# Query weights times key weights per head, ahead of the latents, in a Perceiver block

## What was changed

Per pair of heads, the turned query weights (`wqT`) are multiplied by the turned key weights (`wkT`), a contraction over the 64 numbers of a head, in three products of f16 halves; the product `wqk` is 128x256 for a head. The latents then meet `wqk` once per head, in three products where two stood. The order is now: key weights in 2 fills, query weights, one half of the value weights, four fills of `wqk`, the turned latents, the other value weights, 16 fills of `qq`: 26 in all. The constants come from the last column of `wqk` times the latents, 12 small matmuls into the latents' own fill, and the first batch's context rows are turned after the first latent scores.

```diff
-        T_WK, T_WQ, T_LT, T_WV, T_QT, T_QQ = 0, 4, 5, 6, 8, 16
+        T_WK, T_WQ, T_WP, T_LT, T_QQ = 0, 2, 4, 8, 10
+        T_WV = (3, 9)
...
-            for h in range(H):
-                e = T_WK + h // 4
...
-                for r in range(0, 128, DH):
-                    mm = pe.matmul(half(e, h // 2 % 2)[r:r + DH, h % 2 * 256:h % 2 * 256 + 256],
-                                   wkv_s[:, h * DH:h * DH + DH],
-                                   gt[:].rearrange("p t a -> p (t a)"), start=True, stop=True)
+            for p in range(HG):
+                e = T_WK + p // 4
...
+                mm = pe.matmul(half(e, p // 2 % 2)[:, p % 2 * 256:p % 2 * 256 + 256],
+                               wkv_s[:, p * 128:p * 128 + 128],
+                               gt[:].rearrange("p t a -> p (t a)"), start=True, stop=True)
...
+            for e in range(T_WP, T_LT):
+                pe.wait_ge(s["lo"], max(T_WQ + 1, e - 3))
+                for i in range(2):
+                    p = 2 * (e - T_WP) + i
+                    for k, m in ((0, 0), (0, 1), (1, 0)):
+                        for r in range(2):
+                            own = slice(64 * r, 64 * r + 64)
+                            mm = pe.matmul(half(e, r)[:, i * 256:i * 256 + 256],
+                                           wqT[own, k, p * 128:p * 128 + 128],
+                                           wkT[m][own, p * 256:p * 256 + 256], start=k + m == 0, stop=k == 1,
+                                           skip_group_check=True)
+                mm.then_inc(s["fill"], 1)
...
+            pe.wait_ge(s["hi"], T_LT + 1)
+            pe.wait_ge(s["c_used"], 4)
+            for b in range(B):
+                for k, m in ((0, 0), (0, 1), (1, 0)):
+                    mm = pe.matmul(half(T_LT, 1)[:, 32 * b:32 * b + 32], zlT[:, k, b, :],
+                                   cw[:, m, :, :].rearrange("p t h -> p (t h)"), start=k + m == 0, stop=k == 1,
+                                   skip_group_check=True)
+            mm.then_inc(s["c_done"], 1)
...
-            for h in range(H):
-                e = T_QT + h // 2
...
-                for k, m in ((0, 0), (0, 1), (1, 0)):
-                    for r in range(0, 128, DH):
-                        mm = pe.matmul(half(e, h % 2)[r:r + DH, :], w[k], latT[m], start=k + m == 0, stop=k == 1,
-                                       skip_group_check=True)
...
                 for t in range(2):
-                    for k in range(2):
-                        mm = pe.matmul(half(e, t), wk2[k][:, h, t, :], q2[:, h, :], start=(k == 0), stop=(k == 1))
+                    mm = three(half(e, t), wqk[0][:, h, t, :], wqk[1][:, h, t, :], latT[0], latT[1])
                 mm.then_inc(s["fill"], 1)
...
                 latent_step(0)
+                if first:
+
+                    pe.wait_ge(s["hi"], N_FILL)
                 latent_step(1)
-                if not first:
-                    if b >= 2:
-                        turn_shifts(b - 2)
-                    turn_pairs(b)
+                if first:
+
+                    pe.wait_ge(s["lo"], N_FILL - 1)
+                if b >= 2:
+                    turn_shifts(b - 2)
+                turn_pairs(b)
...
             pe.wait_ge(s["lo"], N_FILL - 2)
-            turn_pairs(0)
-
-            pe.wait_ge(s["c_used"], 2)
-            for b in range(B):
-                for h in range(H):
-                    c = (b * H + h) * 4
-                    mm = pe.matmul(ps[:, 2, c:c + 4], q2[:, h, b * 128:b * 128 + 128],
-                                   cw[:, h, :, :].rearrange("p k t -> p (k t)"), start=True, stop=True)
-            mm.then_inc(s["c_done"], 1)
-            pe.wait_ge(s["lo"], N_FILL)
...
-            after = {T_WQ: 0, T_WV + 1: 1, T_QT + 5: 2, T_QQ + 3: 3}
+            after = {T_WQ: 0, T_LT - 1: 1, T_QQ + 5: 2, T_QQ + 12: 3}
             for e in range(2, N_FILL):
                 low(e)
                 if e in after:
                     context_moments(after[e])
-            dve.wait_ge(s["c_done"], 1)
...
```

More of the change, by code:

```diff
@@ L103, in perceiver_block @@
         wkv_s = reg[:, 1024:3072]
-        wk2 = [w.rearrange("p (h t a) -> p h t a", h=H, t=2)
+        wqk = [w.rearrange("p (h t a) -> p h t a", h=H, t=2)
                for w in (reg[:, 3072:5120].bitcast(F16),
                          zcT[:].rearrange("p u a k -> p (u a k)")[:, 2 * INNER:6 * INNER])]
-        q2 = reg[:, 5120:9216].bitcast(F16).rearrange("p (h n) -> p h n", h=H)
-        wqt = zcT[:].rearrange("p u a k -> p (u a k)")[:, 0:2 * INNER].rearrange("p (a n) -> p a n", a=2)
+        wkT = [reg[:, 5120 + 1024 * k:6144 + 1024 * k].bitcast(F16) for k in range(2)]
+        wqT = zcT[:].rearrange("p u a k -> p (u a k)")[:, 0:2 * INNER].rearrange("p (a n) -> p a n", a=2)
         p32 = reg[:, 0:1024].rearrange("p (j n) -> p j n", j=2)
@@ L125, in perceiver_block @@
         wv = sb("wv", [128, 2, 2, H, DH + 1], F16)
-        cw = sb("cw", [128, H, 2, 2], F16)
+        cw = sb("cw", [128, 2, 2, H], F16)
         wo_s = sb("wo_s", [128, NJ, D], F32)
@@ L224, in prepared @@
             if e < T_WQ:
-                return wk2[part][:, 4 * e:4 * e + 4, :, :].rearrange("p h t a -> p (h t a)"), flat
+                return wkT[part][:, 1024 * e:1024 * e + 1024], flat
             if e == T_WQ:
-                return wqt[:, part, :], flat
-            if T_WV <= e < T_QT:
-                return wv[:, part, e - T_WV, :, 0:DH], src.rearrange("p k (h d) -> p (k h) d", h=8)
+                return wqT[:, part, :], flat
+            if e in T_WV:
+                return wv[:, part, T_WV.index(e), :, 0:DH], src.rearrange("p k (h d) -> p (k h) d", h=8)
             if e == T_LT:
@@ L232, in prepared @@
             if e < T_QQ:
-                k = 2 * (e - T_QT)
-                rows = slice(64 * part, 128)
-                return q2[rows, k:k + 2, :].rearrange("p h n -> p (h n)"), flat[rows]
+                h = 4 * (e - T_WP)
+                return (wqk[part][:, h:h + 4, :, :].rearrange("p (i k) t a -> p k i (t a)", k=2),
+                        src.rearrange("p k (i n) -> p k i n", i=2))
             h = e - T_QQ
@@ L268, in _ @@
             sp.wait_ge(s["slab_free"], B + 2)
-            sp.wait_ge(s["c_done"], 1)
+            sp.wait_ge(s["fill"], N_FILL)
             sp.dma_start(wide, w12).then_inc(s["w_in"], 16)
@@ L495, in _, with value_weights @@
             mm.then_inc(s["cnt_done"], 1)
-            pe.wait_ge(s["gt_done"], 1)
-            for h in range(H):
-                e = T_WK + h // 4
[L500 to L505, removed]
-                for r in range(0, 128, DH):
-                    mm = pe.matmul(half(e, h // 2 % 2)[r:r + DH, h % 2 * 256:h % 2 * 256 + 256],
-                                   wkv_s[:, h * DH:h * DH + DH],
-                                   gt[:].rearrange("p t a -> p (t a)"), start=True, stop=True)
-                if h % 4 == 3:
+            def value_weights(t):
+                e = T_WV[t]
+                for k in range(2):
+                    mm = pe.matmul(half(e, k), gt[:, t, :], wkv_s[:, INNER + k * 512:INNER + k * 512 + 512],
+                                   start=True, stop=True)
+                mm.then_inc(s["fill"], 1)
@@ L512, in _ @@
+            pe.wait_ge(s["gt_done"], 1)
+            for p in range(HG):
+                e = T_WK + p // 4
+                if p % 4 == 0:
+                    pe.wait_ge(s[f"wk_in{p // 4}"], 16)
+                mm = pe.matmul(half(e, p // 2 % 2)[:, p % 2 * 256:p % 2 * 256 + 256],
+                               wkv_s[:, p * 128:p * 128 + 128],
+                               gt[:].rearrange("p t a -> p (t a)"), start=True, stop=True)
+                if p % 4 == 3:
                     mm.then_inc(s["fill"], 1)
@@ L513, in _ @@
             pe.wait_ge(s["wq_in"], 16)
-            pe.wait_ge(s["lo"], T_WQ - 3)
-            for k in range(2):
-                mm = pe.matmul(half(T_WQ, k), gt[:, 1, :], wq_s[:, k * 512:k * 512 + 512], start=True, stop=True)
+            for p in range(HG):
+                mm = pe.matmul(half(T_WQ, p // 4)[:, p % 4 * 128:p % 4 * 128 + 128],
+                               wq_s[:, p * 128:p * 128 + 128], gt[:, 1, :], start=True, stop=True)
             mm.then_inc(s["fill"], 1)
+            pe.wait_ge(s["wv_in"], 16)
@@ L519, in _, with three @@
+            pe.wait_ge(s["meta_done"], 1)
+            pe.wait_ge(s["mb_done"], 1)
+            value_weights(0)
             number, before, pairs, pairs_before = counts(pe)
+            def three(dst, ah, al, bh, bl):
+                pe.matmul(dst, ah, bh, start=True, stop=False)
+                pe.matmul(dst, ah, bl, start=False, stop=False)
+                return pe.matmul(dst, al, bh, start=False, stop=True)
+            for e in range(T_WP, T_LT):
[9 more added lines that the diff above has]
+                                           skip_group_check=True)
+                mm.then_inc(s["fill"], 1)
@@ L526, in _ @@
```

(35 more changed lines are left out.)

## What the kernel has to compute

```python
ln_lat = layer_norm(latents, g2, b2)
q = ln_lat @ Wq
kv = jnp.concatenate([xn, ln_lat], axis=1) @ Wkv          # xn = layer_norm(context, g1, b1)
k, v = jnp.split(kv, 2, axis=-1)
...
weight = jnp.einsum('bhld,bhnd->bhln', q * scale, k * scale)
weight = jnp.where(full_mask[:, None, None, :], weight, neg)
weight = jax.nn.softmax(weight.astype(jnp.float32), axis=-1)
out = jnp.einsum('bhln,bhnd->bhld', weight, v) ... @ Wout
```

## Where the time went without the edit

| what | before |
|---|---|
| time, median of 3 runs | 301.91 us (300.62 to 305.48) |
| the profiled execution | 299.66 us, span 297.9 us |
| PE busy | 250.8 us, 84% of the span |
| DVE busy | 220.8 us, 74% |
| ACT busy | 135.2 us, 45% |
| POOL busy | 127.5 us, 43% |
| chain that ended last | PE 40%, DVE 25%, issue 14%, POOL 9% |

### Profiler output for the unedited kernel

One profiled execution on the slowest core, in us unless ns is written; L12 is line 12 of the kernel. 1 busy time (PEld: TensorE's weight loads), 2 busy tenths in 40 slices (PEclk: granted clock), 3 DMA queues, 4 the chain that ended last, 5 costly groups with the idle time before them and its releaser, 6 DMA issues.

```text
span 297.9 us, 7100 instructions
## 1 busy us (share of the span) xinstructions
PE 250.8 (84%) x2223; PEld 135.8 (46%) x2223; DVE 220.8 (74%) x384; ACT 135.2 (45%) x216; POOL 127.5 (43%) x202
## 2 busy tenths in 40 slices
PE   2999588777777799999999999999979786489994
PEld 1645233444434333556553554446346564343553
DVE  5699589889999886766666564755766888559984
ACT  1467576610202036556455545544544367225541
POOL 3718777842990016444344445444540300103641
PEclk9999987855555579999999999999999999659998
DMA  6500110034000001000000000000000000000000
GB/s 174 180 2 1 35 37 0 1 111 183 2 1 3 2 2 38 13 3 0 2 0 0 0 0 0 2 0 0 1 2 3 2 2 4 0 0 2 1 2 35
DMA packets 5706, 6.33 MB, mean 21 GB/s; under 512 B 1584, under 2 KB 4784, under 8 KB 5552
## 3 DMA queue, kind: packets, MB, share of 16 engines
q1 hardware_dynamic: 5536, 5.98, 6.4%
q10 hardware_dynamic: 144, 0.00, 0.0%
HBM read 5.65 MB, written 0.26 MB: 20 GB/s over the span
## 4 chain that ended last, share of the span: by engine, by line
PE 40%; DVE 25%; issue 14%; POOL 9%; ACT 5%; DMA 2%; DVEq 1%; POOLq 1%; SPq 1%; ACTq 0%
PE ps L620 5%; DVE reg L1404 5%; POOL reg L427 4%; PE ps L538 3%; PE ps L540 3%; PE ps L539 3%; PE ps L672 3%; DVE reg L1433 3%; PE ps L714 3%; PE ps L716 3%; PE ps L715 2%; DVE reg L1439 2%; DVE qq L1303 2%; POOL rs L374 2%; PE ps L689 2%
## 5 line engine op out<-in xcount | busy, mean ns | idle before, releaser
L427 POOL CAST reg<-reg 128x512 f16<-128x512 f32 x64 | 50.5, 789 | 74.8 <-PE ps L716 53.5
L1433 DVE TENSOR_TENSOR reg<-reg 128x512 f16<-128x512 f32 x64 | 44.3, 701 | 34.5 <-POOL reg L427 34.3
L1051 ACT ACTIVATE reg<-ps,reg 128x512 f32<-128x512 f32 x48 | 31.5, 686 | 23.1 <-DVE reg L1433 17.5
L996 ACT ACTIVATE reg<-ps 128x1024 f16<-128x1024 f32 (+2 forms) x24 | 18.1, 754 | 43.0 <-PE ps L589 31.2
L620 PE MATMUL ps<-zcT,qq 128*128 x96 | 24.3, 415 | 8.8 <-DVE reg L1404 4.5
L1404 DVE TENSOR_REDUCE reg<-ps 128x1024 f32 x24 | 28.3, 1220 | 3.1 <-PE ps L620 2.3
L1056 ACT ACTIVATE reg<-ps 128x1024 f16<-128x1024 f32 x16 | 16.4, 1023 | 17.6 <-PE ps L672 15.0
L1439 DVE SCALAR_TENSOR_TENSOR reg<-ps,reg 128x1024 f16<-128x1024 f32 x16 | 19.5, 1221 | 5.9 <-ACT reg L1056 5.9
L996 ACT ACTIVATE qq<-ps 32x144 f32<-32x144 f32 (+7 forms) x38 | 15.2, 418 | 14.4 <-PE ps L764 3.7
L620 PEld LDWEIGHTS ps<-zcT,qq 128*128 128x128 f16 x96 | 10.9, 133 | 21.2 <-DVE reg L1404 11.0
L714 PE MATMUL ps<-reg,zc 128*128 128x512 f16 x48 | 18.3, 381 | 2.5 <-DVE reg L1433 2.4
(11 more groups left out here) (245 smaller groups left out, 555.4 us busy)
## 6 DMA issues: line engine op xcount, KB each, us to landing
reg<-in_L_ffn_w SPq DMA_DIRECT2D x1, 2112.0 KB, 9.1
raw<-in_ctx SPq DMA_DIRECT2D x6, 128.0 KB, 2.2
reg<-in_L_xattn_Wkv SPq DMA_DIRECT2D x2, 256.0 KB, 4.8
reg<-in_L_xattn_Wq SPq DMA_DIRECT2D x1, 512.0 KB, 5.8
reg<-in_L_xattn_Wkv SPq DMA_DIRECT2D x1, 512.0 KB, 6.7
wo_s<-in_L_xattn_Wout SPq DMA_DIRECT2D x1, 512.0 KB, 7.9
xs<-in_x SPq DMA_DIRECT2D x1, 256.0 KB, 4.8
qq<-reg SPq DMA_DIRECT2D x16, 4.0 KB, 1.8
```

The costliest lines, as they stand in the source:

```text
L427: pool.tensor_copy(ph[:, k, :], p32[:, k, :]).then_inc(s["p_hi"], 1)
L996: return act.activation(o, i, ACT.Copy)
L1051: act.activation(p32[:, k, :], ps[:, k, :], ACT.Exp, bias=bias, scale=XSCALE).then_inc(s["exp_done"], 1)
L1433: dve.tensor_tensor(pl[:, k, :], p32[:, k, :], ph[:, k, :], ALU.subtract).then_inc(s["p_ready"], 1)
```

## On the chip

Faster: a run takes 3.7% less time than it did.

| | before | after |
|---|---|---|
| time, median of 4 runs each | 301.48 us (300.62 to 305.48) | 289.88 us (289.39 to 292.11) |
| ratio of the times | | 0.963, 95% interval 0.960 to 0.967 |
| the profiled execution | 299.66 us, span 297.9 us | 289.39 us, span 287.5 us |

The kernel became 3.7% faster (interval 3.3 to 4.1%), 11.6 us by the medians.

The account below looks back on a forecast made before the run. DVE's low halves were taken to pace the preparation. Gains of 7.3 us (fills), 2.1 (constants, turning) and 1 (waits), less 1.1 and perhaps 0.5 on PE, gave about 9 us net: 292.8 us, between 288.5 and 297.5.

Parts of the forecast that it names:

- One premise of that step: Preparation: DVE's low halves set the pace while PE waits for free banks; six fills fewer at 1.217 us save 7.3 us.
- The second step: Behind the fills: constants made early and first context rows turned during the latent maxima gain 2.1 us, about half a microsecond remaining.
- The third step: PE among the sixteen heads: six products a fill instead of four cost 1.1 us, restarts at half clock perhaps another 0.5.
- restarts at half clock: PE after the four product fills: restarting at half clock may cost another 0.5 us.
- The strongest way to end slower: PE stays at half clock among the heads: 21.6 us lost, about 314 us; slower by over 2% had chance 0.04.
- the moments' waits: Preparation: the moments waited 3.6 us for context loads; beginning earlier was counted as 1 us gained.

## Review

### Why the prediction was right, and which term was too small

The prediction said 292.8 us, between 288.5 and 297.5, and faster; 289.88 us was measured, 2.9 us below its figure.

The main cause is that the preparation is one row of fills in which each fill costs a whole step, and six fills of 32 are gone. A step was put at DVE's low half, 1.217 us, so six are 7.3 us; in the timelines the low halves ahead of the heads took 15.8 us before (13 of them) and 8.3 after (7), 7.5 less for six. That a fill is paid in full was shown by computing four heads twice in the kernel after: the preparation grew by 5.18 us, 1.295 us each, and the kernel by 4.7 us by the medians. There the price is TensorE's six products; that the six fills which really went were paid in full is read from the two timelines and was not tried by itself.

One premise of that step holds only in part: that DVE sets the pace of the row while TensorE waits for free banks. It does among the heads before, where DVE was busy for 13.21 of 13.50 us. Among the eight query fills, which the change took away, TensorE was busy without a gap, and ScalarE (ACT), which rounds each fill, waited for it 2.4 us in all (a line of the timeline, and a group of 15.9 to 61.1 us):

```profile
20.95 10.55 PE L552 MATMUL ps<-zlT,zcT 128*64 128x512 f16 x96
```

```profile
L996 ACT ACTIVATE reg<-ps 128x1024 f16<-128x1024 f32 x8 | 8.2, 1023 | 2.4 <-PE ps L552 2.4
```

The roundings started 1.295 us apart, and DVE's low halves, which had started behind, 1.25 us apart. The two paces lie so close that the price of a step hardly changes.

The Trainium skill, page "VectorE: DVE Perf Modes", section "Why PSUM operands drop a tier", says that an f32 operand from PSUM caps DVE at its 1x mode. No low half of this size without an operand in PSUM stands in any run, so the cap itself is not shown; all low halves of 1024 columns took 1.21 to 1.23 us, whether 64 or 128 partitions were written.

The second step, 2.1 us from the constants and the first rows' turning, which left the place behind the fills, was right in size: that stretch went from 2.75 to 0.65 us. Its cause is shown in part. With the constants and the turning put back behind the fills, 1.48 us came back there; in that run the constants were 12 matmuls where 64 had stood, and the turning waited for one low half more than in the kernel before, so how the 2.1 us divide between the place and the fewer matmuls is not shown.

The third step, the price of six products a head in place of four, was 1.6 us and measured 1.6: with four products a head and nothing else changed the preparation was 1.64 us shorter, in one run. Its split was not right. I counted 1.1 us for the longer fills and 0.5 us for restarts at half clock; the granted clock was 1.00 throughout the preparation of the kernel after, and 1.2 us went into the sixteen heads and 0.43 us into the wait for the first head's longer fill (0.86 against 0.43 us). That the restarts cost nothing is partly luck of the execution: in the profile with the constants put back the clock was 0.62 during the four fills of multiplied weights, and the heads began 0.55 us later. The strongest way to end slower, half clock among the heads, did not come up in any profile of the kernel after or its variants.

The Trainium skill, page "TensorE: Matmul & The Clock Gate", section "Wait — 56ns, not 53.3ns?", gives 215.7 ns from start to start for 512 columns at full clock. The chain's 0.21 to 0.22 us a product and 1.295 us for six agree.

The term that was mis-sized is the moments' waits. I saw 3.6 us of waits for context loads and counted 1 us as gained, without following the loads. In the kernel after, the idle time ahead of the moments is 0.2 us in place of 4.5: all of it was gained. The first batch's moments come 3.3 us earlier, so the slab is free and the loads start 3.3 us earlier, while the third batch's moments come 1.2 us later. That these waits had been on the path in full was shown in the kernel before: with nothing changed but the third and fourth moments four low halves later, the preparation was 4.77 us shorter and the kernel took 297.85 us in place of 301.34. So about 4.5 of the 11.8 us gained in the preparation came from the moments' place against their loads, and 3.5 us of the kernel's time could have been had without multiplying the weights first.

The sum closes: 7.3 (fills) + 4.5 (moments: 4.3 of idle time, 0.2 of busy time) + 2.1 (constants and turning) - 1.6 (products) - 0.5 (DVE's wait at the first product of the weights, 0.47 us) = 11.8 us, against 11.76 measured in the preparation and 11.6 by the medians. Some of these overlap by a few tenths, and about 0.5 us more of small copies on DVE is left out; that it closes so well is in part luck.

Nothing behind the first latent maximum changed by an amount that could be told. It takes 236.7 to 239.3 us in the six profiles, without order: 236.8 in the kernel before, 238.2 in the kernel after, 236.7 with four fills more. A cost of one or two us there, from the rows now turned among the maxima, would not show.

### What to carry to other kernels

- When a stage is a row of equal steps behind one engine, count the steps first: a step fewer is worth its whole length, even where another engine's work per step grows, as long as that stays near the pace.
- A wait on the pacing engine was paid in full here, though TensorE ran up to three fills ahead. Before rearranging the arithmetic, follow such a wait to its load, and see whether the instruction that waits can stand a few steps later: here one line was worth 3.5 us.
- When steps go, work that is placed by step number moves against its loads. Work out both ends of the load again, not the gain in steps alone.

### What the runs showed that I had not expected

The clock among the heads before (0.87 from 31.4 to 45 us, 0.81 from 45 to 58.5) went with DVE's waits. PE had no matmul for 3.4 us until 36.7 us, while DVE waited, and products of 512 columns then came 0.43 us apart, until 39.7 us. It had none for 2.15 us until 45.73 us, around DVE's second wait; four products came 0.22 us apart, and the next eight 0.43. In the kernel before with nothing changed but two batches' moments four low halves later, the table of windows reads:

```profile
31.40:45.00 13.60, 12.19 (x58) 4.21 (x54) 13.43 (x15) 12.45 (x12) 10.38 (x23) 1.00 0.14 40
45.00:54.90 9.90, 6.50 (x46) 2.45 (x46) 9.90 (x13) 7.53 (x9) 7.49 (x18) 1.00 0.00 0
```

The clock is 1.00 in both, though PE waited for DVE in the second (busy for 6.50 of 9.90 us, its longest pause among the heads 0.94 us). The half clock had cost little before: DVE had no idle time among its last 12 low halves (13.89 us, 1.16 each).

A loop behind a wait costs issue time that no busy share shows: 0.70 us on PE ahead of the turning in the kernel before, and 0.32 us on DVE between two pairs of moments when DVE had waited for the rows. In the kernel after, where the engines had work right ahead of these loops, PE lost 0.12 us ahead of the turning, and the four moments of a batch took 0.86 us with no gap between the pairs.
